# Scan stages of a two-layer language-model tower: the last sum of y on TensorE and ScalarE instead of VectorE, with a few neighbours moved

### Which function is being tuned?

```python
ssm_p = u @ Wx.T
dt, Bm, Cm = ...                       # each with its own rms norm
delta = jax.nn.softplus(dt @ Wdt.T + dt_bias)
def step(state, xs):
    d_t, B_t, C_t, u_t = xs
    dA = jnp.exp(d_t[..., None] * A)
    state = dA * state + (d_t * u_t)[..., None] * B_t[:, None, :]
    y_t = jnp.einsum('bdn,bn->bd', state, C_t)
    return (state, y_t)
_, ys = jax.lax.scan(step, init, xs)
y = jnp.swapaxes(ys, 0, 1) + u * D_param
y = y * jax.nn.silu(gate)
return y @ W_out.T
```

### What does the change do?

The product u D moves from `finish_y` to TensorE: ScalarE scales the identity by the tile's column of D (`skip_weights`, one of two buffers `diag`), TensorE multiplies `diag` by u as the last term of the sum in YB, and ScalarE copies YB to u (`take_y`, after the decay n = 4 of the next tile). VectorE no longer has `finish_y`. ScalarE's softplus pieces follow the decays 5 to 8 instead of 3 to 6, its tap weights follow decay 9 instead of 7, and `take_u` decay 10 instead of 8. GpSimd's gate for the tile before follows the third piece of dBu instead of the second, ahead of its sum for delta. A semaphore of a memset is renamed into the engine's step counter.

```diff
--- before.py
+++ after.py
@@ -790,6 +790,7 @@
         spl = sb("l1_spl", [P, BANK])
         up = sb("l1_up", [P, TAPS - 1 + BANK])
         taps = sb("l1_taps", [P, TAPS, P])
+        diag = sb("l1_diag", [P, 2, P])
         stats = sb("l1_stats", [P, 8, 2, 6])
         mv = sb("l1_mv", [P, 8, 2])
         lnv = sb("l1_lnv", [P, 8])
@@ -875,7 +876,7 @@
         s_pu = sem("pu")
         s_pg = sem("pg")
         s_up = sem("up_in")
-        s_edge = sem("edge")
+        s_diag = sem("diag")
         s_conv = sem("conv")
         s_taps = sem("taps")
         s_u = sem("u_s")
@@ -885,6 +886,7 @@
         s_wst = [sem(f"win_stored{n}") for n in range(2)]
         s_Tl = sem("T_low")
         s_apart_pool = sem("apart_pool")
+        s_apart_act = sem("apart_act")
         s_ssm = sem("ssm_p")
         s_sqr = sem("sqr")
         s_raw = sem("raw")
@@ -1235,7 +1237,7 @@
                         pool.wait_ge(s_scan, m * NS + (q * 4 + 4))
                         nc.gpsimd.tensor_tensor(dBu[:, q % 2, :, :], du[:, par, :].unsqueeze(1).to_broadcast([P, 4, BANK]),
                                                 rep[:, 4 * q:4 * q + 4, :], ALU.mult).then_inc(s_dBu, 1)
-                        if q == 1 and early >= 1:
+                        if q == 2 and early >= 1:
                             gated(j - 1, 1 - par, half - (1 - par))
                         if q == DELTA_AFTER and last is not True:
                             pool.wait_ge(s_spl, m + 2)
@@ -1403,7 +1405,10 @@
                             pe.wait_ge(s_g, m * 8 + (p + 3))
                         for n in range(1 if p in FOLDED else 2):
                             ins = nc.tensor.matmul(ps[:, YB, :], ident[:], g[:, p % 4, n, :],
-                                                   start=(at_ == 0 and n == 0), stop=(at_ == 7))
+                                                   start=(at_ == 0 and n == 0), stop=False)
+                        if at_ == 7:
+                            pe.wait_ge(s_diag, m + 1)
+                            ins = nc.tensor.matmul(ps[:, YB, :], diag[:, par, :], tile(u, j), start=False, stop=True)
                         ins.then_inc(s_sum, 1)
 
                 if K == LAST:
@@ -1646,6 +1651,15 @@
                                          h2[:, :, BANK - 1:BANK].rearrange("p n a -> p a n"), ACT.Copy)\
                         .then_inc(s_state, 1)
 
+                def skip_weights(j, par):
+                    nc.scalar.activation(diag[:, par, :], ident[:], ACT.Copy, scale=column(j, D_P)).then_inc(s_diag, 1)
+
+                def take_y(j, K=K):
+
+                    act.wait_ge(s_sum, (K * DT + j) * 8 + 16)
+                    apart(act, s_apart_act)
+                    nc.scalar.activation(tile(u, j), ps[:, YB, :], ACT.Copy).then_inc(s_yt, 1)
+
                 def decays(j, par, half, early, last, K=K, more=more):
 
 
@@ -1663,11 +1677,15 @@
                             silu_u(K + 1, j - 2, par, half - 1)
                             silu_gate(K + 1, j - 2, par, half - 1)
                             nc.scalar.preload_act_table_set(LN_EXP)
-                        if 3 <= n < 7 and not last:
-                            softplus(K, j + 1, 1 - par, n - 3)
-                        if n == 7 and more and early >= 1:
+                        if n == 4 and early >= 1:
+                            take_y(j - 1)
+                        if 5 <= n < 9 and not last:
+                            softplus(K, j + 1, 1 - par, n - 5)
+                        if n == 1:
+                            skip_weights(j, par)
+                        if n == 9 and more and early >= 1:
                             tap_weights(K + 1, j - 1)
-                        if n == 8 and more and early >= 1:
+                        if n == 10 and more and early >= 1:
                             take_u(K + 1, j - 1)
                         if K == LAST:
                             late_copies(j, n)
@@ -1676,6 +1694,7 @@
                     for j in range(DT):
                         decays(j, j % 2, j // 2, j, j == DT - 1)
                     late_h4(3)
+                    take_y(DT - 1)
                 else:
                     for j in range(4):
                         decays(j, j % 2, j // 2, j, False)
@@ -1783,8 +1803,7 @@
 
             def no_past(K):
 
-                nc.vector.memset(up[:, 0:TAPS - 1], 0.0).then_inc(s_edge, 1)
-                dve.wait_ge(s_edge, K // 2 + 1)
+                step.link(nc.vector.memset(up[:, 0:TAPS - 1], 0.0))
 
             def conv(K, i, part):
 
@@ -1803,11 +1822,6 @@
             def make_delta(K, j, par):
                 dve.wait_ge(s_spl, K * DT + j + 1)
                 tt_(delta[:, par, :], ps[:, DL, :], delta[:, par, :], ALU.add).then_inc(s_delta, 1)
-
-            def finish_y(K, j):
-                m = K * DT + j
-                dve.wait_ge(s_sum, m * 8 + 16)
-                stt(tile(u, j), tile(u, j), column(j, D_P), ps[:, YB, :], ALU.mult, ALU.add).then_inc(s_yt, 1)
 
             def low(dst, src, high, sem_):
 
@@ -1894,8 +1908,6 @@
                         scan(2 * p)
                         scan(2 * p + 1)
 
-                        if p == 1 and early >= 1:
-                            finish_y(K, j - 1)
                         if K == LAST:
                             late_norm(j, p)
 
@@ -1919,8 +1931,6 @@
                     step.reg, step.at = None, at_ + per * pairs
                     scan_tile(DT - 2, 0, 4, False)
                     scan_tile(DT - 1, 1, 4, True)
-                finish_y(K, DT - 1)
-
                 if K == LATE:
                     normalise_dt_b_c(K + 1)
                     low_ssm(K + 1)
```

### What did one profiled run look like?

One profiled execution on the slowest core, in us unless ns is written; L12 is line 12 of the kernel. 1 busy time (PEld: TensorE's weight loads), 2 busy tenths in 40 slices (PEclk: granted clock), 3 DMA queues, 4 the chain that ended last, 5 costly groups with the idle time before them and its releaser, 6 DMA issues.

```text
span 3517.9 us, 32142 instructions
## 1 busy us (share of the span) xinstructions
PE 2999.9 (85%) x9436; PEld 1753.0 (50%) x9436; DVE 2559.5 (73%) x2679; ACT 1567.6 (45%) x2778; POOL 1883.3 (54%) x818
## 2 busy tenths in 40 slices
PE   2699999698799999977988899879999878788787
PEld 1344444486355555764555557645555433333375
DVE  2555554344799996459999964599999499999834
ACT  1331331243466665225666642356666343444321
POOL 6133120000699995008899940089999287887600
PEclk9799999898899999988999999899999999899898
DMA  8323410487022323441222234212232234344252
GB/s 218 69 60 79 84 30 24 153 314 256 19 100 103 108 99 123 155 149 62 93 95 99 97 130 151 99 52 100 101 109 101 98 109 139 114 133 149 74 185 72
DMA packets 139943, 396.26 MB, mean 113 GB/s; under 512 B 15750, under 2 KB 31680, under 8 KB 127424
## 3 DMA queue, kind: packets, MB, share of 16 engines
q1 hardware_dynamic: 130624, 361.45, 29.6%
q0 software_dynamic: 9216, 33.56, 4.9%
HBM read 306.87 MB, written 88.08 MB: 112 GB/s over the span
## 4 chain that ended last, share of the span: by engine, by line
PE 35%; DVE 26%; issue 9%; ACT 8%; POOL 2%; DMA 1%; ACTq 0%; DVEq 0%; POOLq 0%; SPq 0%
DVE l_ps L1889 18%; PE l_ps L1267 12%; PE l_ps L1432 11%; DVE l_g L1905 6%; PE l_ps L1405 6%; PE l_ps L1359 3%; PE l_ps L1281 2%; ACT l_ps L1660 1%; POOL l_dBu L1236 1%; ACT L1554 1%; ACT l_s L1508 1%; ACT l_taps L1520 1%; ACT l_spl L1510 1%; PE l_ps L1261 1%; ACT l_u L1554 1%
## 5 line engine op out<-in xcount | busy, mean ns | idle before, releaser
L1236 POOL TENSOR_TENSOR l_dBu<-l_s,l_rep 128x2048 f32<-128x2048 f32 x256 | 1165.9, 4555 | 18.7 <-DVE l_ps L1889 18.1
L1405 PE MATMUL l_ps<-l_g,l_ident 128*128 128x512 f32 x1536 | 795.4, 643 | 254.0 <-DVE l_g L1905 253.6
L1660 ACT ACTIVATE l_ps<-l_s,l_cols 128x512 f32<-128x512 f32 x1024 | 676.8, 683 | 428.5 <-DVE l_g L1905 396.7
L1905 DVE TENSOR_TENSOR l_g<-l_ps,l_rep 128x1024 f32<-128x1024 f32 x512 | 626.3, 1223 | 32.3 <-DVE l_ps L1889 0.9
L1889 DVE TENSOR_TENSOR_SCAN l_ps<-l_ps,l_state,l_dBu 128x512 f32<-128x512 f32 x512 | 630.5, 1275 | 5.9 <-ACT l_ps L1660 5.4
L1405 PEld LDWEIGHTS l_ps<-l_g,l_ident 128*128 128x128 f32 x1536 | 297.4, 202 | 612.8 <-issue 308.1
L1889 DVE TENSOR_TENSOR_SCAN l_ps<-l_ps,l_dBu 128x512 f32<-128x512 f32 x512 | 598.5, 1214 | 0.2
L1281 PE MATMUL l_ps<-l_Th,l_w_in_parts 128*128 128x512 f32 x1536 | 593.5, 443 | 4.3 <-ACT l_u L1554 4.3
L1228 POOL TENSOR_TENSOR l_s<-l_s,l_u 128x512 f32<-128x512 f32 x64 | 81.5, 1273 | 731.3 <-DVE l_rep L1861 731.3
L1281 PEld LDWEIGHTS l_ps<-l_Th,l_w_in_parts 128*128 128x128 f32 x1536 | 289.3, 188 | 140.6 <-issue 71.2
L1221 POOL TENSOR_TENSOR l_g<-l_g 128x512 f32<-128x512 f32 x256 | 326.3, 1275 | 43.6 <-DVE l_g L1905 35.8
(11 more groups left out here) (224 smaller groups left out, 4161.7 us busy)
## 6 DMA issues: line engine op xcount, KB each, us to landing
l_w_in_parts<-w_in_split SPq DMA_DIRECT2D x96, 1024.0 KB, 4.8
l_ring<-in_w_out SPq DMA_DIRECT2D x128, 256.0 KB, 3.1
l_w_out_rows<-in_w_out SPq DMA_DIRECT2D x48, 512.0 KB, 3.8
l_ring<-in_w_in SPq DMA_DIRECT2D x32, 512.0 KB, 4.6
w_in_split<-l_wh SPq DMA_DIRECT2D x32, 512.0 KB, 5.4
w_in_split<-l_wl SPq DMA_DIRECT2D x32, 512.0 KB, 6.3
gates<-l_sg_new SPq DMA_DIRECT2D x64, 256.0 KB, 2.0
l_sg_old<-gates SPq DMA_DIRECT2D x64, 256.0 KB, 2.8
```

The lines of the kernel that those rows point to most:

```text
L1236: nc.gpsimd.tensor_tensor(dBu[:, q % 2, :, :], du[:, par, :].unsqueeze(1).to_broadcast([P, 4, BANK]), rep[:, 4 * q:4 * q + 4, :], ALU.mult ...
L1405: ins = nc.tensor.matmul(ps[:, YB, :], ident[:], g[:, p % 4, n, :], start=(at_ == 0 and n == 0), stop=(at_ == 7))
L1660: nc.scalar.activation(ps[:, HB + n % 4, :], delta[:, par, :], ACT.Exp, scale=column(j, A_0 + n))\
L1905: tt_(g[:, p % 4, :, :], h2, rep[:, NS + 2 * p:NS + 2 * p + 2, :], ALU.mult).then_inc(s_g, 1)
```

### How fast was the old version?

| what | value |
|---|---|
| median of 3 runs | 3520.1 us (3514.81 to 3520.38) |
| the profiled execution | 3519.78 us, its span 3517.9 us |
| busy: PE, DVE, ACT, POOL | 2999.9, 2559.5, 1567.6, 1883.3 us |
| granted TensorE clock, mean | 0.942 of full speed |
| chain that ended last | PE 35%, DVE 26%, issue 9%, ACT 8%, POOL 2% |

### What did the forecast say?

The prediction took VectorE to bound the scan stages. Removing the finish (33 us) and its waits (8 us), less slips (3 us) and stage ends (1 us), gives 37 us: 3520 - 37 = 3483 us, range 3458 to 3511 us.

### What happened to the run time?

The edit saved 1.1% of the run time.

The changed kernel takes 3480.94 us (median of 4 runs, 3477.3 to 3484.9) against 3519.93 us for the kernel before (4 runs, 3514.81 to 3520.38). The ratio is 0.9893, with a 95% interval of 0.9876 to 0.991, so it is 39 us faster. The profiled execution took 3477.3 us with a span of 3475.5 us.

What follows compares the result with a forecast made beforehand.

Steps and rivals of the forecast that it cites:

- VectorE sets the end of the scan stages: In the scan stages VectorE is busy 138.5 of 140 us, so work leaving its program shortens the stage.
- 0.51 us per tile, not the 0.72 us that the row shows: Scan stages: scan pairs repeat after 3.51 us, 4.02 us with the finish; removing it saves about 33 us in 64 tiles.
- ScalarE has 9 us per tile free: Scan stages: ScalarE has room for the added copy and small scaling, about 1 us per tile.
- the later gate as the end of a wait of GpSimd: Scan stages: GpSimd's regular 1.73 us idle before the gate waits for the finish; the gate's later place removes it.
- the later softplus as a risk: Scan stages: softplus ends about 2 us later, with delta's sum and the fourth dBu piece queued behind; 3 us off for slips.
- room by TensorE's free share: Scan stages: TensorE's added product takes about 0.9 us per tile, against about 2.2 us idle per tile.
- 8 us of the finish and 8 us of waits: Last unit: its share of the 0.51 us per tile, plus the 8 us of waits won, most of them there.
- 27.7 us of VectorE's idle time before the finish: VectorE idled this long for TensorE's sums in 12 cases; part at stage ends stays, 8 us counted as won.
- The ends of stages, 1 us lost: At the ends of the scan stages, 1 us is taken off the gain.
- Slips of GpSimd, 3 us lost: Scan stages: delta's sum and the fourth dBu piece queue behind later softplus and the gate; 3 us taken off.
- the strongest way to end slower: Softplus, delta, fourth dBu come after VectorE needs them: 64 us lost against 41 us won, about 3543 us; slower 0.08.
- 33 + 8 - 3 - 1 = 37 us: Whole kernel: finish removed 33 us, waits won 8 us, less slips 3 us and stage ends 1 us.

### Why was the prediction right, and where its terms were off?

**The main cause.** The prediction said that VectorE sets the end of the scan stages and that the finish of y leaves its program. That was right. In units 0 to 2 a tile in the middle of a stage fell from 28.63 to 28.10 us (29.57 to 29.07 us in unit 1), 0.5 us, and the three stages became 21.9 us shorter together. With an instruction of nearly the same length put back on VectorE, one that no engine waits for and that waits for nothing of its own, the kernel took 3512.7 us instead of 3480.9 us, and the tile period went to 28.69 us. So the gain is VectorE's time, and not the wait for TensorE, in those units. The step "0.51 us per tile, not the 0.72 us that the row shows, because the finish overlaps its neighbours" was right: spacing of starts, not the length of the instruction, priced it. It counted 16 tiles of each stage, though, and only 15 have a finish between their scans.

**Its condition, which the prediction did not price.** The prediction said that ScalarE has 9 us per tile free. It took the later gate as the end of a wait of GpSimd and the later softplus as a risk, worth minus 3 us. That step was wrong, though it did not move the forecast, which was for the kernel with all of them. The later places are what lets the moved finish gain at all. With the finish moved and all places old the kernel took 3547.8 us, 29 us more than before the change; some 7 us of that lay between the stages. With only ScalarE's places old it took 3541.0 us, with only GpSimd's gate old 3487.5 us.

ScalarE is free on average but not ahead of decays 4 and 5, which VectorE needs next. In units 0 to 2 there stand a switch of function tables and back (1.28 us each), two functions of the projection, and two pieces of softplus. A copy of 0.58 us more in that spot made VectorE wait once per tile in units 0 and 2, and the tile period there was about 29.1 us. In the last unit another chain counted more. The first piece of softplus stands ahead of decay 4 and waits for TensorE's dt product, and TensorE's added product of 1.0 us stands ahead of that. VectorE waited 2.5 to 2.8 us for decay 4 in ten tiles, 27.2 of the 53.7 us that it idled for decays in the whole kernel. So an added product that has room by TensorE's free share lengthened a chain that VectorE waited for; no run separates its part from softplus's place. With softplus two decays later the copy of y takes its place in the queue, and in units 0 to 2 VectorE does not notice. The places without the moved finish gave 11 us (3507.5 against 3518.7 us), half of it in the last unit. So the two parts do not add: -11 us and +29 us alone, -39 us together.

**The last unit, 8 us of the finish and 8 us of waits.** It gained 22.8 us. The mechanism was right and the size too small. Of the 27.7 us of VectorE's idle time before the finish 11.4 us lay here and went entirely, and 2.1 us came back as waits for decays. The finish itself was 11.1 us. The prediction did not see the scaling of the late norm, an instruction the change does not touch: four of them took 9.6 us before and 5.8 us after, because each ends 0.55 us after a long GpSimd instruction that it meets, and now meets it later. With the places moved but the finish still on VectorE they took 6.1 us, so most of this comes from the moved places.

**The ends of stages, 1 us lost.** This term was mis-sized: 8.6 us were lost. Between the last scan of a unit and the first of the next 222.9 us became 227.2 us, and 221.9 became 226.2 us. ScalarE copied the last y behind the projected u, which waits for TensorE, and the gate, the store and the loads of the output product queue behind y. With y copied first, the gaps were 222.9 and 222.4 us and the whole took 3472.6 us. The totals alone would not carry this (3472.6 and 3480.9 us, ratios to the kernel before of 0.9878 and 0.9893, with overlapping intervals); the gaps do.

**Slips of GpSimd, 3 us lost.** The prediction feared that the later softplus and gate delay the sum for delta and the fourth piece of dBu. In the changed kernel the sum for delta waits 1.09 us for softplus, and the fourth dBu is still in time: no idle time of VectorE until dBu shows. This was also the strongest way to end slower that the prediction named (3543 us). The loss that the runs did find lay on ScalarE and on TensorE's dt product, in the kernel with all places old (3547.8 us), so that its nearness to 3543 us is chance.

The forecast of 3483 us met 3480.9 us partly because errors cancelled. The sum counted 33 + 8 - 3 - 1 = 37 us; the stages and the gaps between and after them show 21.9 + 22.8 - 8.6 + 0.8 = 36.9 us. The last unit gave 7 us more than 16, the slips cost nothing where 3 us were taken off, units 0 to 2 gave some 3 us less than 24.5, and the stage ends took 8 us more. That these met is luck; that VectorE's time was the main term is not.

### What carries over to other kernels?

When work leaves the engine that sets the pace, price it by the spacing of its instructions' starts with and without it, and then look at the receiving engine in the very stretch where the work lands: its free share of the tile says nothing about the two instructions that the pacing engine is about to need. Move other work out of that stretch in the same change, above all an instruction that can itself wait, or test the two parts apart before judging either. Ask also what the receiving engine does next: a short product added ahead of one that others wait for makes their wait longer, whatever the engine's free share. At the end of a loop, look again at what the moved step now queues behind: here one order of two copies was worth 8 us.

### What did the runs show of the hardware?

A VectorE scaling of 128x1024 32-bit values from SBUF to SBUF (`tensor_scalar` with two columns) took 1.17 to 3.31 us in the 32 cases in the last unit, four in each of the eight kernels. In all of them it ended 0.54 to 0.56 us after the end of a 4.5 us GpSimd product on SBUF that had started before it. Scalings of the same size in the same kernels with nothing beside them on GpSimd took 0.81 us (L1794 of the changed kernel, 16 cases). So the time for which it is held up is shown as busy time, not as idle time. The longest kind, in the kernel with the moved finish and all places old:

```profile
3189.56 4.50 POOL L1238 TENSOR_TENSOR l_dBu<-l_s,l_rep 128x2048 f32<-128x2048 f32 x1
...
3191.30 3.31 DVE L1893 TENSOR_SCALAR l_xT<-l_xT,l_mv,l_rstd 128x1024 f32<-128x1024 f32 x1
```

The Trainium skill, "SBUF — State Buffer", section "SBUF: two separate sides", says that VectorE and GpSimd share one pair of SBUF ports under an exclusive lock held for a whole instruction, which VectorE needs in its two-port mode. The trace agrees: 3194.61 is 0.55 us after 3194.06, although the scaling had been started 2.8 us before. That the scaling ran in that mode is not shown by any row. Products with one operand in PSUM (the product with C) kept their 1.22 us beside the same GpSimd work.

TensorE's added product, in two instructions of 0.59 us each with starts 0.43 us apart, raised its busy time in a window of unit 0 from 129.2 to 134.8 of 140 us at a granted clock of 1.00 both times, and did not come to set the pace there.
